# Second expert round: the second layer's bias moves from a VectorE operation to a ScalarE write into PSUM

### Which function is being tuned?

```python
h = jax.nn.relu(jnp.einsum('bld,edh->eblh', x, W1) + b1[:, None, None, :])
return jnp.einsum('eblh,ehd->ebld', h, W2) + b2[:, None, None, :]
...
for i in range(TOP_K):
    eo = _selected_expert(boost, topk_idx[:, :, i], W1, b1, W2, b2)
    outs.append(eo)
    if i < TOP_K - 1:
        boost = boost + ALPHA * jax.lax.stop_gradient(eo)
fused = sum((topk_vals[:, :, i:i + 1] * outs[i] for i in range(TOP_K)))
return _layer_norm(residual + fused, ln_gamma, ln_beta)
...
x = x + s * g
```

### What does the change do?

In the second round ScalarE writes the expert's second bias, which lies spread over all 128 partitions, into the product's PSUM buffer after it has evicted the hidden tile. It waits first until VectorE has read the buffer's former tile. TensorE waits for that write and accumulates all its matmuls onto it. VectorE drops the operation that added the weighted bias, and the load of the expert's number into a register. The first round stays as it was.

```diff
+        b2_ok = sem("e_b2_ok"); t1 = sem("e_t1"); ...
...
                         ins = A(hT[:, q % 2, k * P:(k + 1) * P], pT2[:, q % 2, k * P:(k + 1) * P], ACT.Relu,
                                 bias=b1c[:, bass.ds(e * (HE // P) + k, 1)])
                     ins.then_inc(t2c, 1)
+                    if r:
+                        ac.wait_ge(m2c, q - 3)
+                        A(product(q), b2[:, bass.ds(e * D, D)], ACT.Identity).then_inc(b2_ok, 1)
...
                     w = ext[:, 1, n, 3:4].bitcast(F32)
-                    e = dv.value_load(texp[0:1, 1, n:n + 1], min_val=0, max_val=E - 1)
                     dv.wait_ge(r2_in[n % NR2], 16 * (n // NR2 + 1))
-                    link(v_.scalar_tensor_tensor(row2(n)[:, D:], b2[:, bass.ds(e * D, D)], w, row2(n)[:, D:], ALU.mult, ALU.add))
                     dv.wait_ge(m2, NTILE + n + 1)
...
                         pe.wait_ge(m2c, q - 3)
+                    if r:
+                        pe.wait_ge(b2_ok, n + 1)
                     for k in range(HE // P):
                         ins = mm(product(q), hT[:, q % 2, k * P:(k + 1) * P], e_w2[k][:, bass.ds(e * D, D)],
-                                 start=(k == 0), stop=(k == HE // P - 1))
+                                 start=(k == 0 and r == 0), stop=(k == HE // P - 1), skip_group_check=True)
                     ins.then_inc(m2, 1)
```

More of the change, by code:

```diff
@@ L1097, in phase_me @@
         r_in = [sem(f"e_row_in{i}") for i in range(NR)]; r2_in = [sem(f"e_row2_in{i}") for i in range(NR2)]; mx_in = [sem(f"e_mx_in{i}") for i in range(NX)]
-        t1 = sem("e_t1"); t1c = sem("e_t1c"); picked = sem("e_picked")
+        b2_ok = sem("e_b2_ok"); t1 = sem("e_t1"); t1c = sem("e_t1c"); picked = sem("e_picked")
         t2 = sem("e_t2"); t2c = sem("e_t2c"); m2 = sem("e_m2"); m2c = sem("e_m2c")
```

### What did one profiled run look like?

How to read it: one execution, slowest core, us unless ns; L and a number is a source line. 1 busy time by engine, 2 the same in 40 slices (tenths; PEclk the granted TensorE clock), 3 DMA queues, 4 the chain that set the end, 5 groups by cost and what they waited for, 6 DMA issues and landing times. The chain is left out here.

```text
span 2270.1 us, 25377 instructions
## 1 busy us (share of the span) xinstructions
PE 1932.7 (85%) x7956; PEld 1054.2 (46%) x7956; DVE 1681.1 (74%) x2212; ACT 1255.0 (55%) x1646; POOL 1226.1 (54%) x651
## 2 busy tenths in 40 slices
PE   5799889979996998889879998999876678998994
PEld 3436534643563264333325332433342235887883
DVE  3982688278637824699999989999989995333887
ACT  4862685278427822667654665456644344664663
POOL 3601531081118010388788899989986774222675
PEclk9899899989998999999999999899999989999997
DMA  7510550064016304688888899998899994223453
GB/s 195 112 37 0 167 116 15 19 186 93 1 56 160 64 38 72 151 294 298 277 291 301 293 273 286 306 303 287 260 295 371 331 330 144 97 98 98 138 148 93
DMA packets 177318, 402.61 MB, mean 177 GB/s; under 512 B 48175, under 2 KB 77105, under 8 KB 176035
## 3 DMA queue, kind: packets, MB, share of 16 engines
q1 hardware_dynamic: 165154, 371.09, 52.8%
q0 software_dynamic: 12032, 29.90, 4.6%
HBM read 356.30 MB, written 45.51 MB: 177 GB/s over the span
## 5 line engine op out<-in xcount | busy, mean ns | idle before, releaser
L1230 POOL TENSOR_TENSOR late<-late,rows 128x1024 f32<-128x1024 f32 x256 | 603.1, 2364 | 151.0 <-DVE late L1707 148.6
L1880 PE MATMUL m_Q<-late,ident_m 128*128 128x512 f32 x1024 | 527.8, 647 | 151.8 <-POOL late L1230 113.8
L1707 DVE TENSOR_TENSOR_SCAN late<-m_Q,late 128x1024 f32<-128x1024 f32 x256 | 586.2, 2290 | 46.9 <-ACT m_Q L1416 18.9
L1416 ACT ACTIVATE m_Q<-late,acol 128x1024 f32<-128x1024 f32 x256 | 286.1, 1117 | 362.4 <-DVE late L1707 360.8
L1880 PEld LDWEIGHTS m_Q<-late,ident_m 128*128 128x128 f32 x1024 | 194.2, 201 | 451.2 <-POOL late L1230 250.5
L1700 DVE TENSOR_TENSOR late<-m_Q,rows 128x1024 f32<-128x1024 f32 x256 | 307.0, 1199 | 14.0 <-DMA rows<-bc_s 13.8
L492 DVE SCALAR_TENSOR_TENSOR early<-early,work 128x1024 f32<-128x1024 f32 x128 | 155.9, 1218 | 32.7 <-ACT early L628 30.4
L1943 PE MATMUL m_Q<-late 128*128 128x128 f32 x1248 | 159.0, 282 | 9.1 <-issue 1.5
L1943 PEld LDWEIGHTS m_Q<-late 128*128 128x128 f32 x1248 | 147.5, 194 | 35.8 <-issue 34.4
L313 POOL TENSOR_TENSOR qkh<-early,qkh 128x1024 bf16<-128x1024 f32 x12 | 25.5, 2129 | 245.9 <-ACT qkh L596 245.9
L636 ACT ACTIVATE early<-early 128x1024 f32<-128x1024 f32 x128 | 134.8, 1053 | 42.0 <-DVE early L497 40.8
(11 more groups left out here) (234 smaller groups left out, 3363.2 us busy)
## 6 DMA issues: line engine op xcount, KB each, us to landing
rows<-bc_s SPq DMA_DIRECT2D x512, 512.0 KB, 5.7
rows<-st_s SPq DMA_DIRECT2D x64, 384.0 KB, 5.7
st_s<-qkh SPq DMA_DIRECT2D x16, 768.0 KB, 6.2
r_s<-late SPq DMA_DIRECT2D x39, 256.0 KB, 2.0
rows<-st_s SPq DMA_DIRECT2D x64, 128.0 KB, 6.4
xin<-in_x SPq DMA_DIRECT2D x4, 1024.0 KB, 8.7
xres<-in_x SPq DMA_DIRECT2D x4, 1024.0 KB, 5.7
mx_s<-s SPq DMA_DIRECT2D x4, 1024.0 KB, 4.5
```

What stands on the lines that cost most here:

```text
L1230: nc.gpsimd.tensor_tensor(pr[:, n % NH, :], h[:, n % NH, :], cb[:, n % NCB, :], ALU.mult).then_inc(pr_ok, 1)
L1416: A(dA[:, :], dt[:, (b * KI + m) % 2, :], ACT.Exp, scale=acol[:, m, i % NS:i % NS + 1]).then_inc(dA_ok, 1)
L1707: v_.tensor_tensor_scan(h[:, n % NH, :], dA[:, :], dB[:, n % 2, :], 0.0, ALU.mult, ALU.add).then_inc(h_ok, 1)
L1880: ins = mm(half(Y, c), ident[:, :], half(pr[:, n % NH, :], c), start=False, stop=(n % NS == NS - 1), skip_group_check=True)
```

### How fast was the old version?

| what | value |
|---|---|
| median of 3 runs | 2265.43 us (2264.91 to 2271.63) |
| the profiled execution, its span | 2271.86 us, 2270.1 us |
| mean granted TensorE clock | 0.948 of full speed |
| busy over the span: TensorE matmul, VectorE | 85%, 74% |
| busy over the span: ScalarE, GpSimd | 55%, 54% |
| busy from 2150 to 2200 us: TensorE matmul, VectorE | 48.57 us, 43.70 us of 50 |
| busy from 2150 to 2200 us: ScalarE, GpSimd | 33.81 us, 34.85 us of 50 |
| busy from 2250 to 2271 us: TensorE matmul, VectorE | 0.00 us, 11.37 us of 21 |

### What happened to the run time?

Run time went down by 0.55%.

| kernel | median, us | runs |
|---|---|---|
| before | 2269.13 (2264.91 to 2273.22) | 6 |
| with the change | 2256.29 (2251.99 to 2260.31) | 6 |

The change made the kernel faster by 12.84 us: the ratio of the times is 0.9945, with a 95% interval of 0.9929 to 0.9961.

What follows compares the result with a forecast made beforehand. The prediction took VectorE to bound the second round. Backlog of 8.6 us, 2.2 us at the end and up to 2 us of TensorE stalls, less 0.4 us, gave about 11.5 us less: 2254 us, range 2250 to 2261.

Steps and rivals of the forecast that it cites:

- VectorE sets the pace with 4.44 us a tile: Second round before the change: VectorE's normalisations of three tiles are 13.33 us apart, against TensorE's products 4.08 us apart.
- the excess piles up as a backlog: TensorE runs ahead into four PSUM buffers; VectorE reads tile 35 late, and 8.6 us of backlog go.
- TensorE becomes the limit: Second round after the change: VectorE saves about 2.3 us per three tiles, needing about 11.1 against TensorE's 12.2.
- ScalarE's write of about 0.38 us: ScalarE's added operation, in front of its copy of the same shape, should fit into the copy's 1.04 us wait for TensorE.
- The write's own wait: ScalarE's new wait for VectorE's read of four tiles ago should be met long before, once there is no backlog.
- TensorE's small stalls: Stalls of TensorE in the second round may give back up to 2 us more.
- The end loses 2.2 us: Last three tiles, after the penultimate normalisation, lose about 0.75 us each on VectorE; the last bias takes 0.4 us back.

### Why was the prediction right?

**The main cause.** VectorE was the engine that set the second round's pace, and the change took the bias operation and a register load off it. The round is counted here from the start of its second product to the span's end: 184.5 us before and 171.0 after. With only these two put back beside the new write the kernel took 2269.71 us, a ratio to before of 1.0005, and the round again 184.5 us; with the write taken out and VectorE's relief kept it took 2253.27 us, and the round 171.3 us against 171.0 with the write. So the relief of VectorE is the whole gain that shows, and the write by ScalarE is neither its cause nor a cost that shows.

Measured by the distance of VectorE's normalisations, or of TensorE's products once they set the pace, the changed kernel, the one before and four others made from them line up:

| kernel | three tiles, us | paced by | second round, us |
|---|---|---|---|
| before, operation done twice | 14.90 | VectorE | 203.1 |
| before | 13.33 | VectorE | 184.5 |
| with the change, operation and register load put back | 13.33 | VectorE | 184.5 |
| before, register load left out | 12.68 | VectorE | 176.1 |
| with the change | 12.2 | TensorE | 171.0 |
| with the change, write left out | 12.2 | TensorE | 171.3 |

From row to row, 1 us off VectorE's three tiles is worth 11.8 us ((203.1 - 184.5) / 1.57) to 12.9 us ((184.5 - 176.1) / 0.65), about the 13 groups of three in 39 tiles, and 10.6 us on the last step ((176.1 - 171.0) / 0.48), in which TensorE's 12.2 us is reached.

**Step by step.**

- *VectorE sets the pace with 4.44 us a tile, TensorE needs 4.08, and the excess piles up as a backlog.* Right: the backlog behind the product of tile 35, from its end until VectorE reads it, was 8.64 us and went to 0.13.
- *VectorE loses about 2.3 us per three tiles and needs 11.1; TensorE becomes the limit.* Right: products are 4.07 us apart and VectorE idles 1.22 us per three tiles, so it needs 11.0. With only the register load left out three tiles took 0.65 us less; the other 1.7 us are put down to the operation, and done a second time it added 1.57 us.
- *ScalarE's write of about 0.38 us fits in the 1.04 us wait for the turned tile.* Right: it took 0.40 us, and the wait fell to 0.77. The write's own wait, for VectorE's read of the tile four before, showed no idle time over 38 writes.
- *TensorE's small stalls give back up to 2 us.* A little low, 2.4 us. The prediction named no cause for these stalls, and no product waited for one of the four PSUM buffers: TensorE's list of waits from 2103 to 2229 us has only two waits of products, 2.0 us together, both for a relu. Tile 33's product, which begins at 2218.57 us, is one of them. Its buffer had been read about 8 us earlier, at 2210.33; it starts late behind a relu that stands behind a silu waiting for VectorE's normalisation. Timeline of the kernel before (start us, duration us, engine, line, idle before):

```profile
2210.33 0.48 DVE L1768 SCALAR_TENSOR_TENSOR rows<-m_Q,ext,late 128x256 f32<-128x256 f32 x1
...
2216.06 1.28 DVE L1789 SCALAR_TENSOR_TENSOR rows<-rows,rs_e,gamma 128x256 f32<-128x256 f32 x3
2216.58 0.42 ACT L1606 ACTIVATE rows<-rows 128x256 f32<-128x256 f32 x1 [1.54 <-DVE rows L1789]
2217.29 1.14 ACT L1600 ACTIVATE late<-m_Q,e_b1c 128x128 f32<-128x128 f32 x4 [0.29 <-PE m_Q L1943]
...
2218.57 0.69 PE L1956 MATMUL m_Q<-m_xi,late 128*128 x2 [1.19 <-ACT late L1600]
```

- *The end loses 2.2 us and gets 0.4 back for the last bias write, 1.8 in all.* Mis-sized: it measured 2.7 us. From VectorE's read of tile 35 to the start of the last normalisation it was 17.9 us before (2237.00 to 2254.88) and 15.4 after (2219.76 to 2235.16). The write's 0.4 us never reached the path: the last product was done at 2230.48 us, and VectorE came to read it at 2231.58.

The terms measured 8.5 + 2.4 + 2.7 = 13.6 us in the traces and 12.84 us by the medians, where 11.5 was forecast. The time of 2256.29 us lies 2.3 us above the forecast of 2254, although the gain was larger, because the forecast started from 2265.43 us, while the kernel before had a median of 2269.13 over the runs it is compared with; the low start and the low gain partly cancel in the time.

**Busy time against pace.** The Trainium skill, page "Perfetto Trace Analysis", section "Optimizing Scalar/DVE Operations", says that work may go from VectorE to ScalarE when VectorE is saturated; the 12.84 us agree. The same page of the Trainium skill, section "Identifying the Most-Contended Engine", ranks VectorE by its share of busy time, warns that the busy share of matmuls says little about how close TensorE is to its peak, and takes the busy share of its weight loads, beside the share of peak arithmetic, instead. The trace agrees: from 2150 to 2200 us before, matmuls were busy 48.57 of 50 us, weight loads 42.26 and VectorE 43.70, and VectorE set the round's length; in the same stretch after the change the weight loads' 42.02 us stand above VectorE's 41.87, and TensorE sets it. These margins are small, and busy time does not show how full VectorE was: the 11.0 us over 38 tiles that the register load took count as idle, and with only that load left out VectorE was busy 46.17 of the same 50 us in a round 8.4 us shorter.

### What carries over to other kernels?

Compare engines by the distance of their repeated work, not by busy time alone, and count the gaps that a register load leaves in front of an operation as that engine's work. Relief of the engine that sets the pace pays per tile only down to the next engine's period: VectorE lost about 2.3 us of work per three tiles, of which 1.1 (13.33 to 12.2) were paid at about 12 us each over the round, and the rest is now waiting. Before starting matmuls on a value that ScalarE wrote into PSUM, know that the Trainium skill's page "PSUM — Partial Sum Buffer", section "The four PSUM rules", says that a matmul that does not start a group adds only where an earlier matmul left the written bit set, and that 0 is the only value to write there that is safe whether the bit is set or not. Here the first round's products covered the same columns, and the reference draws the second bias with a spread of 2.0, so the kernel depends on that addition. No run here shows the rule: the times and traces do not hold the sums.

### What did the runs show of the hardware?

- A register load on VectorE is no busy time in the profile and still cost as much as a short operation: without it the 128 x 256 addition, 0.48 us itself, lost 11.0 us of idle time over 38 tiles, and the second round fell by 8.4 us.
- An ACTIVATE of 128 x 256 from SBUF into PSUM, behind four of 128 x 128, took 0.40 us of busy time and shortened ScalarE's next wait by only 0.29 us, since it started while the one before it was draining.
- By an estimate from these means, GpSimd is close behind TensorE now: the three indirect DMAs of a tile take 1026, 974 and 1024 ns with some 0.30 us ahead of each, 3.9 us of the 4.07 us a tile. No run here made GpSimd the limit (groups by line of the kernel after, 2077 to 2240 us):

```profile
L1320 POOL DMA_INDIRECT rows<-mx_s,ext x39 | 38.0, 974 | 11.9 <-issue 9.1 <-DVE rows L1769 1.8 <-DVE rows L1798 0.9
L1324 POOL DMA_INDIRECT out<-rows,ext x35 | 35.8, 1024 | 17.6 <-issue 8.9 <-DVE rows L1798 8.4 <-DVE rows L1796 0.3
L1315 POOL DMA_INDIRECT late<-r_s,ext x30 | 30.8, 1026 | 31.7 <-DVE rows L1769 17.8 <-issue 8.8 <-PE m_Q L1925 4.7
```
